# LSTM and Fourier feed-forward kernel: the 512-point transform of the weight folded a second time, by even and odd frequencies

### What is the reference?

```python
def lstm_step(h_prev, c_prev, xp_t):            # xp = einsum('sbi,ih->sbh', input_seq, w) + bias
    g = xp_t + h_prev @ u
    ig, fg, og = split(sigmoid(g[:, :3 * H])); c_cand = tanh(g[:, 3 * H:])
    c = fg * c_prev + ig * c_cand
    return og * tanh(c), c
def ffn(x):
    y_freq = einsum('bnd,do->bno', fft(x, axis=-1), complex(w_freq_real, w_freq_imag))
    return real(ifft(y_freq, axis=-1)) + bias
# x: (8, 1024, 512) float32
x = x + layernorm(lstm(layernorm(x)))
x = x + layernorm(ffn(layernorm(x)))
```

### Which lines change?

The cosine half of the table is folded once more by even and odd frequencies, and so is the sine half. The table has 642 columns where it had 1284. The products of a transform, 48 as before, cover 128, 130 or 256 columns each, where they covered 256, 258 or 512; the number of columns streamed is half. The host lays out the spectrum with even frequencies first. On the device, each of the four unfolds of M has six VectorE operations (three before) through a new tile `halves`, with a wait between the first three and the last three; ScalarE copies two quarters of a bank in place of one half. Each of the eight folds of x2 has six VectorE operations (three before), the last two behind a wait for the first four.

```diff
 
 def basis_columns(D):
 
-    half = D // 2
-    spans = [(0, half + 2)] * (half // P) + [(0, D)] + [(half, D)] * (half // P - 1)
+    assert D == 4 * P
+    spans = [(P, 2 * P + 2), (0, P), (P, 3 * P), (3 * P, D)]
     starts = [sum(b - a for a, b in spans[:r]) for r in range(len(spans) + 1)]
     return spans, starts
 
...
         h_tile = sb("h_tile", [P, H])
         blank_hi = left_lo[1]
         xn = sb("xn", [P, D])
+        halves = sb("halves", [P, 2, HALF + 2])
         bias_all = sb("bias_all", [P, 4, H])
 
 
...
                 eng.wait_ge(first_loaded[piece], 16)
             else:
                 eng.wait_ge(weight_loaded[load, piece], 16)
+
+        def by_quarter(row):
+
+            quarters = row.rearrange("p (a b n) -> p a b n", a=2, b=2)
+            return quarters[:, :, 1, :], quarters[:, :, 0, :]
 
         def flat(tile):
             return tile[:].rearrange("p k n -> p (k n)")
...
                 right_hi = t_hi[:, s:s + b - a]
 
                 c = HALF if r == OPENING else a
-                pe.matmul(bank[:, a:b], hi, right_hi, start=start, stop=False)
-                pe.matmul(bank[:, c:b], hi, t_lo[:, s + c - a:s + b - a], start=False, stop=False)
-                return pe.matmul(bank[:, a:b], lo, right_hi, start=False, stop=stop)
+                pe.matmul(bank[:, a:b], hi, right_hi, start=start, stop=False, skip_group_check=True)
+                pe.matmul(bank[:, c:b], hi, t_lo[:, s + c - a:s + b - a], start=False, stop=False,
+                          skip_group_check=True)
+                return pe.matmul(bank[:, a:b], lo, right_hi, start=False, stop=stop, skip_group_check=True)
 
 
             OPENING = KC // 2
...
                 for r in chunks:
                     pe.wait_ge(f_lo_ready, CHUNK_ORDER.index(r) + 1)
                     mm = basis_products(psum[:, M_BANKS[j], :], f_hi[:, r, columns], f_lo[:, r, columns], r,
-                                        r == OPENING, r == KC - 1)
+                                        r != 0, r != OPENING)
                 return mm
 
             def m_chunks(d, chunks):
...
 
                     pe.wait_ge(g_lo_ready, max(G_ORDER.index(r), G_ORDER.index(d)) + 1)
                     mm = basis_products(psum[:, M_BANKS[d], :], g_hi[:, r, columns], g_lo[r][:, columns], r,
-                                        r == OPENING, r == KC - 1)
+                                        r != 0, r != OPENING)
                 return mm
 
             def feed_forward(t):
...
                 act.activation(g_hi[:, j, :], psum[:, M_BANKS[j], :], ACT.Copy, scale=1.0 / D
                                ).then_inc(g_hi_ready, 1)
 
-            def m_sin_part(n):
+            def m_second_part(n):
                 act.wait_ge(m_done, n + 1)
-                at_least(act, m_unfolded, 3 * (n - 1))
-                act.copy(m_sin[:, n % 2, :], psum[:, M_BANKS[G_ORDER[n]], HALF:D]).then_inc(m_sin_ready, 1)
+                at_least(act, m_halved, 3 * (n - 1))
+                _, second = by_quarter(psum[:, M_BANKS[G_ORDER[n]], :])
+                act.copy(m_second[:, n % 2, :].rearrange("p (a n) -> p a n", a=2), second).then_inc(m_second_ready, 1)
 
             def m_hi_part(n):
                 act.wait_ge(m_unfolded, 3 * (n + 1))
...
             def x2_norm(t):
                 if t == 0:
                     dve.wait_ge(m_done, KC)
-                at_least(dve, x2_folded, 3 * t)
+                at_least(dve, x2_folded, 2 * t)
                 at_least(dve, blocks_written["x2"], 16 * turns_before("x2", t))
                 normalize(x1_st, t, xn2[:], x_at[t], x1_rstd_ready).then_inc(xn2_ready, 1)
 
             def x2_fold(t):
                 dve.wait_ge(xn2_ready, t + 1)
+                if t == 0:
+                    dve.wait_ge(m_unfolded, 3 * KC)
+                dve.tensor_copy(halves[:, :, 0:HALF + 1:HALF], xn2[:, 0:D:P].rearrange("p (i h) -> p h i", h=2)
+                                ).then_inc(x2_halved, 1)
+                dve.tensor_add(halves[:, 0, 1:HALF], xn2[:, 1:HALF], xn2[:, D - 1:HALF:-1]).then_inc(x2_halved, 1)
+                dve.tensor_sub(halves[:, 1, 1:HALF], xn2[:, 1:HALF], xn2[:, D - 1:HALF:-1]).then_inc(x2_halved, 1)
+                dve.wait_ge(x2_halved, 4 * t + 1)
+                dve.tensor_scalar_mul(halves[:, 1, HALF:HALF + 1], xn2[:, 3 * P:3 * P + 1], -1.0).then_inc(x2_halved, 1)
+                dve.wait_ge(x2_halved, 4 * (t + 1))
                 wait_tile_free("x2", t, x2_turned, x2_lo_ready)
-                dve.tensor_copy(x2[:, 0:D:HALF], xn2[:, 0:D:HALF]).then_inc(x2_folded, 1)
-                dve.tensor_add(x2[:, 1:HALF], xn2[:, 1:HALF], xn2[:, D - 1:HALF:-1]).then_inc(x2_folded, 1)
-                dve.tensor_sub(x2[:, HALF + 1:D], xn2[:, 1:HALF], xn2[:, D - 1:HALF:-1]).then_inc(x2_folded, 1)
+                sums, differences = by_quarter(x2[:])
+                dve.tensor_add(sums, halves[:, :, 0:P], halves[:, :, HALF:P:-1]).then_inc(x2_folded, 1)
+                dve.tensor_sub(differences, halves[:, :, 0:P], halves[:, :, HALF:P:-1]).then_inc(x2_folded, 1)
 
             def x2_lo_part(t):
                 dve.wait_ge(x2_hi_ready, t + 1)
...
                                          ).then_inc(g_lo_ready, 1)
 
             def m_unfold(n):
-                bank, m, sine = psum[:, M_BANKS[G_ORDER[n]], :], m_raw[:, G_ORDER[n], :], m_sin[:, n % 2, :]
+                bank, m = psum[:, M_BANKS[G_ORDER[n]], :], m_raw[:, G_ORDER[n], :]
+                first, second = by_quarter(bank)[0], m_second[:, n % 2, :].rearrange("p (a n) -> p a n", a=2)
                 dve.wait_ge(m_done, n + 1)
-                dve.wait_ge(m_sin_ready, n + 1)
-                dve.tensor_copy(m[:, 0:D:HALF], bank[:, 0:D:HALF]).then_inc(m_unfolded, 1)
-                dve.tensor_add(m[:, 1:HALF], bank[:, 1:HALF], sine[:, 1:HALF]).then_inc(m_unfolded, 1)
-                dve.tensor_sub(m[:, D - 1:HALF:-1], bank[:, 1:HALF], sine[:, 1:HALF]).then_inc(m_unfolded, 1)
+                at_least(dve, m_unfolded, 3 * n)
+                dve.wait_ge(m_second_ready, n + 1)
+                dve.tensor_copy(halves[:, :, P], bank[:, HALF:D:P]).then_inc(m_halved, 1)
+                dve.tensor_add(halves[:, :, 0:P], first, second).then_inc(m_halved, 1)
+                dve.tensor_sub(halves[:, :, HALF:P:-1], first, second).then_inc(m_halved, 1)
+                dve.wait_ge(m_halved, 3 * (n + 1))
+                dve.tensor_copy(m[:, 0:D:HALF], halves[:, 0, 0:HALF + 1:HALF]).then_inc(m_unfolded, 1)
+                dve.tensor_add(m[:, 1:HALF], halves[:, 0, 1:HALF], halves[:, 1, 1:HALF]).then_inc(m_unfolded, 1)
+                dve.tensor_sub(m[:, D - 1:HALF:-1], halves[:, 0, 1:HALF], halves[:, 1, 1:HALF]).then_inc(m_unfolded, 1)
 
             def m_lo_part(n):
                 d = G_ORDER[n]
...
 
     import numpy as np
 
-    half = n // 2
-    index = np.outer(np.arange(n), np.arange(n))
+    quarter = n // 4
+    even, odd = 2 * np.arange(quarter), 2 * np.arange(quarter) + 1
+    slot = np.arange(quarter)
+    turn = 2.0 * np.pi / n
+
+    def cos(rows, columns):
+        return np.cos(turn * (np.outer(rows, columns) % n))
+
+    def sin(rows, columns):
+        return np.sin(turn * (np.outer(rows, columns) % n))
+
     full = np.zeros((n, n))
-    full[:half + 1, :half + 1] = np.cos(2.0 * np.pi * (index[:half + 1, :half + 1] % n) / n)
-    full[half + 1:, half + 1:] = np.sin(2.0 * np.pi * (index[1:half, 1:half] % n) / n)
+    second_cos, first_cos, first_sin, second_sin = (slice(q * quarter, (q + 1) * quarter) for q in range(4))
+    full[0:quarter, first_cos] = cos(even, slot)
+    full[0:quarter, 2 * quarter] = cos(even, [quarter])[:, 0]
+    full[quarter:2 * quarter, second_cos] = cos(odd, slot)
+    full[2 * quarter, first_cos] = cos([n // 2], slot)[0]
+    full[2 * quarter, 2 * quarter] = 1.0
+    full[2 * quarter + 1:3 * quarter, 2 * quarter + 1:3 * quarter] = sin(even[1:], slot[1:])
+    full[3 * quarter:, 3 * quarter] = sin(odd, [quarter])[:, 0]
+    full[3 * quarter:, 3 * quarter + 1:] = sin(odd, slot[1:])
     spans, _ = basis_columns(n)
     table = np.concatenate([full[r * P:(r + 1) * P, a:b] for r, (a, b) in enumerate(spans)], axis=1)
     def twelve_bits(a):
```

More of the change, by code:

```diff
@@ L165, in build @@
             g_lo = [sb(f"g_lo{j}", [P, D], F32R, making_g) for j in range(KC)]
-            m_sin = sb("m_sin", [P, 2, HALF], F32, making_g)
+            m_second = sb("m_second", [P, 2, HALF], F32, making_g)
         xn2 = sb("xn2", [P, D])
@@ L177, in build @@
         x_after = sb("x_after", [P, T - X_FIRST - 1, D])
-        sb("fill_after", [P, 2 * (STARTS[-1] + 4) - (T - X_FIRST - 1) * D])
         with ExitStack() as folding:
@@ L278, in build @@
         m_done = sem("m_done")
-        m_sin_ready = sem("m_sin_ready")
+        m_second_ready = sem("m_second_ready")
+        m_halved = sem("m_halved")
         m_unfolded = sem("m_unfolded")
@@ L314, in build @@
         xn2_ready = sem("xn2_ready")
+        x2_halved = sem("x2_halved")
```

(25 more changed lines are left out.)

### What does the profiler show before the change?

One profiled execution on the slowest core, in us unless ns is written; L12 is line 12 of the kernel. 1 busy time (PEld: TensorE's weight loads), 2 busy tenths in 40 slices (PEclk: granted clock), 3 DMA queues, 4 the chain that ended last, 5 costly groups with the idle time before them and its releaser, 6 DMA issues.

```text
span 220.7 us, 2782 instructions; the slowest of 8 cores (219.1 to 220.7 us)
## 1 busy us (share of the span) xinstructions
PE 212.5 (96%) x957; PEld 172.3 (78%) x957; DVE 143.9 (65%) x298; ACT 94.5 (43%) x152; POOL 35.5 (16%) x58
## 2 busy tenths in 40 slices
PE   7999999999999999999999999999999999999980
PEld 5557888888889889888887888888888888788870
DVE  3635679999985684745792499526970588135983
ACT  3567768780674303453413533156212641236141
POOL 4100000314000040000040005100420023001283
PEclk9999999999999999999999999999999999999998
DMA  5899999813400033421325123350244012300023
GB/s 117 237 358 335 291 339 349 307 53 102 118 21 0 3 93 98 131 83 27 113 76 157 38 78 115 116 122 0 82 122 133 0 49 52 137 6 0 0 105 133
DMA packets 20536, 25.89 MB, mean 117 GB/s; under 512 B 2085, under 2 KB 11557, under 8 KB 20266
## 3 DMA queue, kind: packets, MB, share of 16 engines
q1 hardware_dynamic: 20370, 25.58, 37.4%
q10 hardware_dynamic: 152, 0.14, 0.2%
HBM read 18.89 MB, written 6.82 MB: 116 GB/s over the span
## 4 chain that ended last, share of the span: by engine, by line
PE 92%; POOL 2%; DVE 1%; issue 1%; ACT 1%; POOLq 1%; DVEq 0%
PE psum L503 81%; PE psum L628 2%; PE psum L586 2%; PE psum L584 2%; PE psum L585 2%; POOL y_late L1349 1%; PE psum L639 1%; PE psum L472 1%; POOL y_rstd L1320 1%; POOLq L106 1%; PE psum L640 1%; PE psum L480 0%; DVE left_lo L1009 0%; DVE w_lo_c L1018 0%; ACT x_late_hi L858 0%
## 5 line engine op out<-in xcount | busy, mean ns | idle before, releaser
L1320 POOL TENSOR_TENSOR h_rstd<-h_ve,minus_half 128x1 f32<-128x1 f32 x8 | 5.3, 662 | 94.8 <-DVE h_ve L966 94.8
L1320 POOL TENSOR_TENSOR x_rstd<-x_ve,minus_half 128x1 f32<-128x1 f32 x16 | 13.6, 848 | 32.5 <-DVE x_ve L966 32.5
L1009 DVE TENSOR_TENSOR left_lo<-xn,left_hi 128x512 fp32r<-128x512 f32 x5 | 3.5, 692 | 21.6 <-ACT left_hi L753 21.6
L790 ACT COPY psum<-bias_all 128x512 f32<-128x512 f32 x28 | 16.5, 591 | 0.8
L503 PE MATMUL psum<-w_hi,left_hi 128*128 128x512 f32 x60 | 16.7, 395 | 0.0
L503 PE MATMUL psum<-w_hi,left_lo 128*128 128x512 f32 x60 | 16.5, 391 | 0.0
L761 ACT CAST left_hi<-gate_c 128x512 fp32r<-128x512 f32 x6 | 3.7, 621 | 29.3 <-DMA gate_c<-blocks_h 29.3
L503 PE MATMUL psum<-w_lo,left_hi 128*128 128x512 f32 x60 | 16.2, 392 | 0.0
L778 ACT ACTIVATE gate_c<-psum 128x512 f32<-128x512 f32 x8 | 4.8, 599 | 24.4 <-PE psum L503 24.4
L503 PE MATMUL psum<-u_hi,left_hi 128*128 128x512 f32 x56 | 15.1, 392 | 0.0
L503 PE MATMUL psum<-u_lo,left_hi 128*128 128x512 f32 x56 | 15.1, 392 | 0.0
(11 more groups left out here) (172 smaller groups left out, 507.5 us busy)
## 6 DMA issues: line engine op xcount, KB each, us to landing
w_lo_raw<-w SPq DMA_DIRECT2D x4, 512.0 KB, 11.6
u_lo_raw<-u SPq DMA_DIRECT2D x4, 512.0 KB, 14.2
stage<-spectrum SPq DMA_DIRECT2D x2, 1024.0 KB, 17.1
blocks_x<-xn SPq DMA_DIRECT2D x7, 256.0 KB, 2.2
x<-blocks_x SPq DMA_DIRECT2D x28, 64.0 KB, 2.4
blocks_h<-gate_io SPq DMA_DIRECT2D x6, 256.0 KB, 2.1
gate_c<-blocks_h SPq DMA_DIRECT2D x24, 64.0 KB, 2.2
blocks_x<-gate_f SPq DMA_DIRECT2D x5, 256.0 KB, 2.1
```

The source lines that it names most:

```text
L790: act.copy(psum[:, bank_of(t, g), :], bias_all[:, g, :]).then_inc(seeded[bank_of(t, g)], 1)
L1009: dve.tensor_sub(*lo_views(left_lo[side], left_hi[side], "x", t)).then_inc(x_lo_ready, 1)
L1320: pool.tensor_tensor(r[:, t, :], ve[:, t, :], minus_half[:], ALU.pow).then_inc(ready, 1)
```

### How long did it take before?

| what | before |
|---|---|
| time, median of 3 runs | 222.1 us (221.99 to 222.14) |
| the profiled execution's own time | 222.41 us |
| its span (slowest core; others from 219.1) | 220.7 us |
| TensorE busy (957 products) | 212.5 us, 96% |
| VectorE busy | 143.9 us, 65% |
| ScalarE busy | 94.5 us, 43% |
| chain that ended last: TensorE's share | 92% |
| first transform on TensorE | 65.33 to 71.96 us |
| second transform on TensorE | 82.94 to 89.6 us |
| granted TensorE clock of the cores | 0.994 to 0.997 |

### What was predicted before the run?

The prediction took TensorE, busy 96% of the span, to bound the kernel. A net +3.0 us at h of step 3 and about 0.5 us from the last fold before the tail gave 225.6 us, between 222.0 and 231.5.

### What happened to the run time?

Slower: a run takes 3.1% more time than it did.

The changed kernel takes 228.81 us (228.33 to 230.13, 6 runs), the kernel before 222.11 us (221.49 to 222.44, 6 runs). The ratio is 1.0309, 95% interval 1.0294 to 1.0325: 3.1% slower. In some executions of any of these kernels the cores of one die run at a lower granted clock and the time is several per cent longer; every time here is the median of the other executions. The profiled execution took 228.57 us with a span of 226.8 us (the other cores from 224.0).

A forecast was written before the change was run, and what follows sets the result against it.

The forecast's parts named there:

- only the wide products shrink: Both transforms on TensorE: only the 16 products of 512 columns get shorter, saving 1.8 us, half in each transform.
- h of step 3 comes 3.9 us later against the second transform's start: VectorE's chain after the second transform: longer unfolds of M and two longer x2 folds delay h by 3.9 us.
- 1.9 and 1.0: VectorE's chain: four unfolds add 3.4 us, of which 1.5 is absorbed; each x2 fold gains about 1.0 us.
- 3.0 us at that point: At h of step 3: 3.9 us later against a second transform starting 0.9 us earlier, so +3.0 us.
- 0.5 us at the tail: The last fold of x2 before the tail adds about 0.5 us.
- The rival for a higher time: Transforms on TensorE: narrow products slower than wide ones, 0.2 us each, time near 231 us; no chance of its own given.
- The rival for a faster kernel: Transforms: 128-column products step in 0.06 us, giving 6.6 us; DMA leg 1 to 2 us shorter; 221 us; chance of faster 0.12.

### Why was the prediction right in direction and 3.2 us short?

The main cause of the measured loss is VectorE's work on a chain without slack: its extra operations for unfolding M and folding x2 made TensorE wait, and cost 7.2 us by runs, against 2.9 us that the narrow products give (222.53 us for the kernel before on that chip, 219.64 us with the narrow products alone, 226.87 us with the extra operations added, tiles placed alike in all three). Part of the 7.2 us is a lower TensorE clock after the waits: in the profiled executions the two cores whose clock did not fall had spans of 222.0 and 223.8 us, the others up to 225.1, and with the narrow products alone all spans were 217.0 to 217.9 us. On top came some 2 us from a shifted placement of tiles (228.81 us).

- The forecast doubted that half the columns would halve the time. It took the step from one product to the next to stay at 0.12 us below 256 columns, so that only the wide products shrink, for 1.8 us. That was the right mechanism: products of 128 columns stepped in 0.11 us where those of 256 had stepped in 0.12. The term was small by 0.7 us: the two transforms together went from 13.2 to 10.8 us in the trace, and the narrow products alone made the kernel 2.9 us faster. The Trainium skill, in TensorE: Matmul & The Clock Gate, section Back-to-back issue gap, has the step in a stream of weight loads and products set by both, at about 81 ns for 128 columns. The trace agrees that the step is not set by the columns alone, since it hardly fell from 256 to 128 of them; its 111 ns, measured for fp32r, decides over the Trainium skill's figure here.
- "h of step 3 comes 3.9 us later against the second transform's start" held: 3.8 us in the trace (24.34 to 28.15 us). The unfolds of M put the normalization of the first x2 1.8 us later, and each of two folds of x2 took 0.86 us more, where the forecast had 1.9 and 1.0. The DMA leg behind h was 1.2 us shorter (8.1 us where it was 9.3), which the sum of the forecast had not counted, so the first products on that h came 2.65 us later (36.93 us after the second transform's start, 34.28 before).
- The forecast's 3.0 us at that point and 0.5 us at the tail left out later waits on the same chain: for the lower half of h, which stands behind one more fold of x2, and for the feed-forward products, 1.3 us together after that in the profiled core. The tail from the last h to the end grew by 0.4 us. By the trace of that core these terms make 2.65 + 1.3 + 0.4, less 1.25 us for the first transform: 3.1 us, where the forecast had 3.5. That the two sums are close is in part luck: the shorter DMA leg and the waits left out nearly cancel.
- The step that failed is the one that wasn't there: products outside the diff were taken as unchanged.
- The rival for a higher time, narrow products at 0.2 us each, was wrong: they stepped in 0.11. The range reached up to 231.5 us because of that rival, and the time rose towards it for other reasons, so that the range held 228.81 us is luck in part. The rival for a faster kernel needed products at 0.06 us.

Left open: what share of the 7.2 us is order and what share is amount. With the folds moved behind h of step 3, the waits of that step vanished, but the time stayed at 226.96 us since a wait of 4.1 us arose one step later on the slowest core. The fastest core of that run waited 1.08 us there and had a span of 219.1 us with the same work, so amount alone does not set the loss.

### What carries over to other kernels?

Before trading matrix products for vector operations, find which engine's program order holds the next dependent step, and price the operations there, not by the busy share (VectorE was at 65%). Narrower products saved here only down to the step that the narrowest instruction in the trace before already showed, 0.11 us. When a change adds or drops a tile, list the addresses of all operands before and after; a step that differs in products that nobody touched is the sign.

### What did the runs show of the hardware?

- A product of fp32r operands is 2% slower (a step of 0.2333 us for 512 columns, otherwise 0.2288 us) when its streamed operand starts 32 bytes past a multiple of 64 in SBUF and its stationary operand at a multiple. With both 32 bytes past, or both at a multiple, it is 0.229 us. Why, no run here shows, and the stationary operand was not shifted alone.
- 128-column fp32r products with a weight load each step in 0.11 us. Where one of 128 columns stood between two of 256, the steps were 0.17 and 0.07 us, 0.24 us for the pair.
- In the changed kernel with its tiles put back at multiples of 64 bytes, TensorE waited three times between 108 and 121 us on every core, the last time for 1.6 to 1.9 us. On six cores the granted clock then fell to 0.50, the lower of its two levels (1.2 GHz); on two cores with waits just as long it stayed at 1.00. On core 1 four products stepped on after 1.7 us in place of 0.92, and the mean granted clock from 115 to 125 us was 0.68 (0.83 on the other five).
